# Twelve unit slots, four output buffers, and tile stores issued by ScalarE in a two-layer convolution kernel

## The edit

SyncE no longer issues `store_tile`; ScalarE does, after it has squared the second half of the tile's rows. The second part has twelve slots for loaded units; the four new ones lie in `mixed`, `sides`, `halves` and `halves_y`, tiles of the first part. Unit 8 is loaded after the last tile's DOWN step has read `mixed`, units 9 and 10 after the last matmul of the first part, unit 11 and later ones after the last rows are finished; each unit waits only for the tile of y1 that holds its rows. The output buffers go from eight to four: one in `both_weights`, three in `yst`. `stored` has four semaphores, and VectorE waits before the addition of unit u for the store of unit u-4.

```diff
--- before.py
+++ after.py
@@ -72,7 +72,8 @@
 WIN, STEP = 16, 14
 NWIN = (H - WIN) // STEP + 1
 UNITS = -(-NWIN // 2)
-UN = 8
+EARLY_U = 8
+UN = 12
 Y1_GAP = 17
 
 FIRST_PIECES = ((slice(0, 1), slice(0, CB // 2)), (slice(0, 1), slice(CB // 2, CB)), (slice(1, 2), slice(0, CB)))
@@ -146,15 +147,14 @@
 
         UC = 2 * W
         JP = J_OUT + 2
-        yin = [xs[2 * (s // 4)][:, (s % 4) * UC:(s % 4 + 1) * UC] for s in range(UN)]
+        yin = [xs[2 * (s // 4)][:, (s % 4) * UC:(s % 4 + 1) * UC] for s in range(EARLY_U)]
+        yin += [mixed[:, 0:UC], sides[:, 0:2 * UC].bitcast(F32), halves[:, 4 * UC:6 * UC].bitcast(F32),
+                halves_y[:, 0:UC]]
         u_parts = [xs[1][:, s * 2 * CB * JP:(s + 1) * 2 * CB * JP].bitcast(F16)
                    .rearrange("p (w h c j) -> p w h c j", w=2, h=2, c=CB) for s in range(4)]
         u_nrm = [halves[:, s * 2 * UC:(s + 1) * 2 * UC].bitcast(F32) for s in range(2)]
-        yout = [mixed[:, 0:UC], halves[:, 4 * UC:6 * UC].bitcast(F32), sides[:, 0:2 * UC].bitcast(F32),
-                halves_y[:, 0:UC], both_weights[:, 0:2 * UC].bitcast(F32)]
-        FREE_OUT = len(yout)
-        yout += [yst[:, s * UC:(s + 1) * UC] for s in range(Y_TILES)]
-        NO = len(yout)
+        yout = [both_weights[:, 0:2 * UC].bitcast(F32)]
+        yout += [yst[:, n % Y_TILES * UC:(n % Y_TILES + 1) * UC] for n in range(CHUNKS - Y_TILES, CHUNKS)]
         NB1 = 3 * P
         b1f, pos = [xs[2][:, n * NB1:(n + 1) * NB1] for n in range(2)]
 
@@ -198,7 +198,7 @@
             sem("first_hi_ready"), sem("first_lo_ready"), sem("first_split_ready"))
         u_split_ready, u_conv_done = sem("u_split_ready"), sem("u_conv_done")
         added = [sem(f"added{s}") for s in range(UN)]
-        stored = [sem(f"stored{s}") for s in range(NO)]
+        stored = [sem(f"stored{s}") for s in range(4)]
 
         def part_rows(t):
             return t.rearrange("p (a j) -> p a j", j=J_IN)
@@ -245,9 +245,14 @@
 
         def unit_loaded(u):
 
-            if u < UN:
-                return first_loaded[u // (UN // 2)], 16 * C
-            return yin_loaded[u % UN], 32 * (u // UN - 1) + 16 * len(windows(u))
+            if u < EARLY_U:
+                return first_loaded[u // (EARLY_U // 2)], 16 * C
+            before = u // UN - (u % UN < EARLY_U)
+            return yin_loaded[u % UN], 32 * before + 16 * len(windows(u))
+
+        def rows_tile(u):
+
+            return CHUNKS - TILES + min(2 * STEP * u + STEP * (len(windows(u)) - 1) + WIN - 1, H - 1) // (RB * A_T)
 
         def unit_added(u):
 
@@ -255,8 +260,8 @@
 
         def unit_stored(u):
 
-            twice = (u % NO == 0) + (u == UNITS - 1)
-            return stored[u % NO], 16 * (u // NO + 1 + twice)
+            twice = (u % 4 == 0) + (u == UNITS - 1)
+            return stored[u % 4], 16 * (u // 4 + 1 + twice)
 
         block = ctx.enter_context(nc.Block())
 
@@ -284,28 +289,20 @@
                 sp.dma_start(side[r][P_HALF:P].rearrange("p (h e) -> p h e", h=2),
                              both_halves[r][0:P_HALF, :, PS:]).then_inc(side_ready[r], 16)
 
-            def store_tile(n):
-
-                k, t = divmod(n, TILES)
-                s, q = n % Y_TILES, RB * A_T * t
-                tile = yst[:, s * SUB * PY:(s + 1) * SUB * PY]
-                sp.wait_ge(rows_ready, SUB * (n + 1))
-                rows = y1[k:k + 1, q:q + RB * A_T, :].rearrange("k (a r) w -> (k r) a w", r=RB)
-                rows = rows.rearrange("r a (c j) -> r c a j", c=CB)
-                rows = rows.rearrange("r c a j -> (r c) a j")
-                sp.dma_start(rows, tile.rearrange("p (a j) -> p a j", a=A_T)).then_inc(y_stored[s], 16)
-
             def load_channel(bank, c):
 
-                q = (c * (H + Y1_GAP) + UN * STEP * bank) * W
-                src = bass.AP(y1.tensor, y1.offset + q, [[W, WIN], [STEP * W, UN], [1, W]])
-                dst = xs[2 * bank][c::C, 0:UN // 2 * UC].rearrange("q (w e) -> q w e", w=UN)
+                q = (c * (H + Y1_GAP) + EARLY_U * STEP * bank) * W
+                src = bass.AP(y1.tensor, y1.offset + q, [[W, WIN], [STEP * W, EARLY_U], [1, W]])
+                dst = xs[2 * bank][c::C, 0:EARLY_U // 2 * UC].rearrange("q (w e) -> q w e", w=EARLY_U)
                 sp.dma_start(dst, src).then_inc(first_loaded[bank], 16)
 
             def load_unit(u):
 
                 s = u % UN
-                sp.wait_ge(*unit_added(u - UN))
+                if u >= UN:
+                    sp.wait_ge(*unit_added(u - UN))
+                if rows_tile(u) > rows_tile(u - 1):
+                    sp.wait_ge(*tile_stored(rows_tile(u)))
                 for w in windows(u):
                     q = STEP * (2 * u + w)
                     sp.dma_start(yin[s][:, w * W:(w + 1) * W],
@@ -332,8 +329,6 @@
 
                 ahead, part = divmod(m + LEAD, PARTS)
                 k, t = divmod(ahead, TILES)
-                if m % PARTS == UP and m >= PARTS:
-                    store_tile(m // PARTS - 1)
                 if ahead < CHUNKS:
                     stack_side(m + LEAD)
                     if 0 <= m < LEAD:
@@ -366,14 +361,17 @@
                     sp.wait_ge(*tile_stored(CHUNKS - TILES))
                     for bank in range(2):
                         load_channel(bank, NCH - 1)
-            store_tile(CHUNKS - 1)
-
-            for n in range(CHUNKS - Y_TILES, CHUNKS):
-                sp.wait_ge(*tile_stored(n))
-            for u in range(UN, UNITS):
+
+            sp.wait_ge(lo_ready, PARTS * (CHUNKS - 1) + DOWN + 1)
+            load_unit(EARLY_U)
+            sp.wait_ge(part_done, PARTS * CHUNKS)
+            load_unit(EARLY_U + 1)
+            load_unit(EARLY_U + 2)
+            sp.wait_ge(rows_ready, SUB * CHUNKS)
+            for u in range(EARLY_U + 3, UNITS):
                 load_unit(u)
-            for u in range(UNITS - NO, UNITS):
-                sp.wait_ge(*unit_stored(u))
+            for s in range(4):
+                sp.wait_ge(*unit_stored(UNITS - 4 + (s - UNITS) % 4))
 
         @block.gpsimd
         def _(pool):
@@ -564,6 +562,17 @@
                 after(act, squared, done - 1)
                 nc.scalar.activation(junk, y_rows(n, i), ACT.Square, bias=unlevel[:, k:k + 1],
                                      accum_out=ysq[:, done:done + 1]).then_inc(squared, 1)
+
+            def store_tile(n):
+
+                k, t = divmod(n, TILES)
+                s, q = n % Y_TILES, RB * A_T * t
+                tile = yst[:, s * SUB * PY:(s + 1) * SUB * PY]
+                act.wait_ge(rows_ready, SUB * (n + 1))
+                rows = y1[k:k + 1, q:q + RB * A_T, :].rearrange("k (a r) w -> (k r) a w", r=RB)
+                rows = rows.rearrange("r a (c j) -> r c a j", c=CB)
+                rows = rows.rearrange("r c a j -> (r c) a j")
+                act.dma_start(rows, tile.rearrange("p (a j) -> p a j", a=A_T)).then_inc(y_stored[s], 16)
 
             def high_weights(k):
                 act.wait_ge(wgain_ready, k + 1)
@@ -603,8 +612,10 @@
                         square_rows(n - 1, 1)
                     if part == UP and n >= 1:
                         square_rows(n - 1, 0)
+                        store_tile(n - 1)
             square_rows(CHUNKS - 1, 1)
             square_rows(CHUNKS - 1, 0)
+            store_tile(CHUNKS - 1)
 
             def split_unit(u):
                 v = u % UN
@@ -647,7 +658,7 @@
             def store_unit(u):
 
                 act.wait_ge(*unit_added(u))
-                out, q = yout[u % NO], 2 * STEP * u + 1
+                out, q = yout[u % 4], 2 * STEP * u + 1
                 if u == 0:
                     act.dma_start(y2[0:WIN - 1, :, :].rearrange("r c e -> (r c) e"),
                                  out[0:P - C, 0:W]).then_inc(stored[0], 16)
@@ -655,13 +666,13 @@
                                  out[C:P - C, W:]).then_inc(stored[0], 16)
                 elif len(windows(u)) == 2:
                     act.dma_start(y2[q:q + 2 * STEP, :, :].rearrange("(w r) c e -> (r c) w e", w=2),
-                                 out[C:P - C, :].rearrange("p (w e) -> p w e", w=2)).then_inc(stored[u % NO], 16)
+                                 out[C:P - C, :].rearrange("p (w e) -> p w e", w=2)).then_inc(stored[u % 4], 16)
                 else:
                     for half in range(2):
                         cols = slice(half * W // 2, (half + 1) * W // 2)
                         act.wait_ge(added[u % UN], u // UN + 1 + half)
                         act.dma_start(y2[q:H, :, cols].rearrange("r c e -> (r c) e"),
-                                     out[C:P, cols]).then_inc(stored[u % NO], 16)
+                                     out[C:P, cols]).then_inc(stored[u % 4], 16)
 
             act.wait_ge(vr_ready, 1)
             nc.scalar.activation(rt[:], vr[:], ACT.Sqrt, scale=-1.0).then_inc(rt_ready, 1)
@@ -871,7 +882,7 @@
                 cols = slice(b0 * W // 2, b1 * W // 2)
                 bank = 4 * (u % 2)
                 nc.vector.scalar_tensor_tensor(
```

(11 more changed lines are left out.)

## The program it belongs to

```python
def _gn(v, G=4, eps=1e-5):
    g = v.reshape(B_, G, C_ // G, H_, W_)
    m = jnp.mean(g, axis=(2, 3, 4), keepdims=True)
    s = jnp.var(g, axis=(2, 3, 4), keepdims=True)
    return ((g - m) / jnp.sqrt(s + eps)).reshape(v.shape)

# x is (8, 8, 1024, 1024) f32
x = x + _L0_conv_ref(_gn(x), L0_conv_w)                    # 13x13, depthwise, reflect padding
x = x + _L1_conv_ref(_gn(x), L1_conv_weight, L1_conv_bias) # 3x3, w = sign(w) * mean|w|, edge padding
```

## Where the time went without the edit

| what | value |
|---|---|
| median of 3 runs | 617.44 us |
| the profiled execution's own time | 621.14 us |
| its span on the slowest core (core 2) | 619.3 us |
| spans of the 8 cores | 609.1 to 619.3 us |
| busy: TensorE, VectorE, ScalarE, GpSimd | 86%, 81%, 66%, 21% |
| end of the first part's last matmul | about 391.6 us |
| first matmul of the second part | 398.1 us |
| VectorE's last addition ends | 613 us |

### One profiled run, no edit

How to read it: one execution, slowest core, us unless ns; L and a number is a source line. 1 busy time by engine, 2 the same in 40 slices (tenths; PEclk the granted TensorE clock), 3 DMA queues, 4 the chain that set the end, 5 groups by cost and what they waited for, 6 DMA issues and landing times.

```text
span 619.3 us, 7981 instructions; the slowest of 8 cores (609.1 to 619.3 us)
## 1 busy us (share of the span) xinstructions
PE 531.6 (86%) x2914; PEld 237.3 (38%) x2914; DVE 504.7 (81%) x583; ACT 410.4 (66%) x453; POOL 130.9 (21%) x69
## 2 busy tenths in 40 slices
PE   0009799999999999999999998599999789888895
PEld 0003234434443434434344333255555344444452
DVE  3789989889999799998799852698887677777794
ACT  0036847787877787877787854599766667666760
POOL 1035333333334333334342500000000000000000
PEclk9999989999999999999999999799999999999999
DMA  8985999999989999775569999939999999999986
GB/s 225 311 254 137 264 284 236 285 260 227 277 221 239 273 267 292 211 196 144 147 154 231 249 223 230 278 78 319 323 317 323 303 313 332 316 328 307 329 297 224
DMA packets 111595, 158.31 MB, mean 256 GB/s; under 512 B 5837, under 2 KB 84557, under 8 KB 111557
## 3 DMA queue, kind: packets, MB, share of 16 engines
q1 hardware_dynamic: 102624, 124.25, 75.6%
q10 hardware_dynamic: 8933, 33.56, 14.4%
HBM read 77.90 MB, written 67.11 MB: 234 GB/s over the span
## 4 chain that ended last, share of the span: by engine, by line
PE 51%; DMA 26%; DVE 10%; issue 4%; ACT 4%; SPq 3%; DVEq 0%; ACTq 0%
PE acc L423 33%; DMA x<-y 18%; PE acc L439 9%; PE acc L504 6%; DMA sides<-halves 5%; DMA x<-in_xb 3%; DVE halves L784 3%; SPq L267 2%; DVE xbn L705 2%; ACT halves L618 2%; PE acc L499 1%; PE acc L494 1%; ACT x L623 1%; DVE yst L797 1%; ACT x L630 1%
## 5 line engine op out<-in xcount | busy, mean ns | idle before, releaser
L423 PE MATMUL acc<-halves,both_weights 128*128 128x512 f16 x1152 | 264.2, 386 | 9.6 <-DVE both_weights L777 7.2
L504 PE MATMUL acc<-x,sign 128*128 128x512 f16 x584 | 177.0, 385 | 18.7 <-ACT x L644 15.6
L423 PEld LDWEIGHTS acc<-halves,both_weights 128*128 128x128 f16 x1152 | 109.5, 99 | 159.5 <-issue 30.0
L856 DVE TENSOR_TENSOR x<-halves,x 128x2048 f16<-128x2048 f32 (+2 forms) x39 | 84.0, 2155 | 36.4 <-ACT x L623 36.1
L784 DVE SCALAR_TENSOR_TENSOR halves<-x,gain,halves 128x1040 f16<-128x1040 f32 x64 | 94.4, 1476 | 17.0 <-ACT halves L548 16.9
L618 ACT ACTIVATE halves<-x,shift_n,gain_y 128x2048 f32<-128x2048 f32 (+1 forms) x35 | 72.4, 2067 | 46.7 <-DMA x<-y 46.2
L797 DVE SCALAR_TENSOR_TENSOR yst<-acc,unscale,halves_y 128x1024 f32<-128x1024 f32 x64 | 81.7, 1277 | 17.7 <-PE acc L441 11.1
L391 POOL TENSOR_TENSOR mixed<-x 128x1040 f32<-128x1040 f32 x32 | 64.6, 2019 | 140.8 <-DVE halves L784 130.4
L705 DVE BATCH_NORM_STATS2 xbn<-x 128x6 f32<-128x508 f32 (+1 forms) x128 | 79.2, 667 | 16.0 <-DMA x<-in_xb 15.7
L556 ACT ACTIVATE halves_y<-acc,level,unscale 128x1024 f32<-128x1024 f32 x32 | 38.5, 1204 | 72.5 <-PE acc L423 37.9
L565 ACT ACTIVATE square_buf<-yst,unlevel 128x1024 f16<-128x1024 f32 x64 | 72.7, 1136 | 18.1 <-DVE yst L797 18.1
(11 more groups left out here) (87 smaller groups left out, 379.8 us busy)
## 6 DMA issues: line engine op xcount, KB each, us to landing
x<-y SPq DMA_DIRECT2D x73, 512.0 KB, 22.2
y<-yst SPq DMA_DIRECT2D x32, 1024.0 KB, 7.5
x<-in_xb SPq DMA_DIRECT2D x56, 520.0 KB, 7.2
sides<-halves SPq DMA_DIRECT2D x96, 130.0 KB, 5.1
y<-yst ACTq DMA_DIRECT2D x12, 896.0 KB, 11.8
x<-in_xb SPq DMA_DIRECT2D x8, 585.0 KB, 7.2
y<-halves ACTq DMA_DIRECT2D x5, 896.0 KB, 12.6
y<-sides ACTq DMA_DIRECT2D x5, 896.0 KB, 14.0
```

What stands on the lines that cost most here:

```text
L423: mm = nc.tensor.matmul(sums(part)[:, a:a + 4, :], wt[k % 2][:, w:w + P], part_rows(src[r])[:, a:a + 4, j:j + J_OUT], start=starts and j = ...
L504: mm = nc.tensor.matmul(out, wt, src[:, c0 + tap - 1:c1 + tap - 1, 1:1 + J_OUT], start=first, stop=last)
L856: nc.vector.tensor_tensor(dst[:, ws, 1, cs, 1:1 + J_OUT], src, dst[:, ws, 0, cs, 1:1 + J_OUT], ALU.subtract).then_inc(ready, 1)
```

## Measured

New time over old: 0.9814, so faster.

The kernel after takes 605.88 us (median of 5 runs, 604.9 to 606.26). The ratio to before is 0.9814 (95% interval 0.98 to 0.9827): 11.5 us less than 617.44. It was timed a second time beside the last experiment, 0.9817 (0.9786 to 0.9849). In some executions of these kernels the cores of one die run at a lower clock and take 40 us longer or more; no time given here is of such an execution.

The account below looks back on a forecast made before the run. The prediction took transfers to set the second part's pace, with DMA engines 0.98 busy at 316 GB/s. Its sum was 617.4 - 13.3 (early loads) + 1 (costs) = 605 us, range 596 to 614 us.

Parts of the forecast that it names:

- that term: Second part: units 8 to 11 load earlier, taking 4.2 MB out of the saturated stretch, 13.3 us less.
- room for this: Second part: TensorE's floor allows the gain, 35 units at 6.2 instead of 5.28 us, 32 us.
- I give 1 us to the costs: Tile stores on ScalarE: 16 us of issues; delays and freed side copies cancel within 2 us; 1 us added.
- 98% busy: First part, where tile stores move to ScalarE: TensorE is 98% busy, so delays and side-copy gain cancel within 2 us.
- Four output buffers: just under the transfers' pace: Second part: addition, store issue and landing take 22 us for four units, 5.5 us each, against 6.2 us.
- The prediction's way to slower: Second part: stores land in 20 us, four buffers take 6.85 us a unit, +23 us, 628 us; chance of slower 0.09.

Follow-up runs that it names:

- the last experiment: The kernel after with all twelve slots and a fifth output buffer made from room left in sides and square_buf: 603.2 us, ratio 0.9764.

## Looking back

### Why the prediction was right, and where terms of its sum missed

**The outcome, 605.9 us for a forecast of 605.** Main cause: of what is loaded for the second part, four units (4.2 MB) no longer fall into the stretch from about 410 us on, in which the DMA engines are busy all the time at some 320 GB/s a core, but into the 40 us around the boundary of the two parts. When the four loads were held back until the first units had been added, all else as after, the kernel took 616.4 us, and the second part 211.0 us instead of 200.3 on the mean of the eight cores (the "mean core" below). Depth is not the cause: that kernel has the same twelve slots, and it waited for loads as before.

**The size of that term** was given as 13.3 us (4.2 MB at 316 GB/s). Taking this head start of four units away cost 10 us on the slowest core and 11.1 on the mean core. In the windows 3.7 MB of the 4.2 had moved, which at 320 GB/s is 11.6 us. The twelfth slot alone was worth 4.0 us on the mean core, for 3.3 us by the same rule. The prediction also said that TensorE leaves room for this, 32 us, from 35 units at 6.2 instead of 5.28 us. The room was smaller: the 37 units, the last of half size, at 5.28 us are 193 us, an estimate, of the 212.9 us that the second part took, so 20 us; it was enough for the 13.3, but not by much. In the kernel with twelve slots and five output buffers, TensorE idles for 2.5 us of the second part on the mean core (14.7 before, 4.1 after).

**"I give 1 us to the costs" of the moved tile stores: wrong, in sign.** With the stores moved to ScalarE and nothing else changed the kernel took 613.6 us, 3.6 us less than before. The prediction weighed ScalarE's issue time against side copies (the small DMAs that put side columns where TensorE needs them) that queue behind stores, and set them equal. The issues took 0.37 us in 29 of 32 cases on the slowest core, less than the 0.51 us assumed, but the last three took 17.3 us, which makes 28 us instead of 16 (23 on the mean core). Little of it was on the path: 2 us at the start of the second part, on that core alone. A cost that the prediction did not have was bigger: with the stores moved the first part's last rows wait some 7 us for the store of an earlier tile. TensorE's waits for side copies fell from 5.9 to 2.3 us a core. The trace of before had it: side copies that stood 6.79 and 8.99 us in SyncE's queue right behind a store. "98% busy" hid it: on core 2 that holds from 100 to 340 us (235.4 of 240 us), but from 340 to 380 us TensorE was busy for only 36.9 of 40 us on the mean core, and for 40.0 with the stores moved. The Trainium skill ("DMA: Bandwidth & Descriptors", section "Issuing engines are not separate DMA queues") says that starting DMAs from several engines only saves the sequencer's time, which is usually small relative to the DMA. The traces agree that throughput stays: 319 against 316 GB/s between 480 and 520 us. The sequencer's time was not small here: SyncE's sequencer spent 107.5 us on the 96 side copies before and 57.7 with the stores moved, and the move was worth 3.6 us.

**The two halves were taken as separate terms; they are not.** Slots and buffers without the moved stores gave 4.1 us (a median of 614.6 us, the mean core at 604.1), the moved stores alone 3.6, both together 11.5. What the trace shows of it is mainly the queue again. With the stores on SyncE the loads of the four early units stand behind tile stores: units 9 to 11 were issued 8 us later than in the kernel after, and the last of them had landed at 422.2 instead of 409.3 us. In the two stretches from 380 and from 400 us that kernel moved 256 and 285 GB/s, against 264 and 331 after; the difference, 1.1 MB, is 3.4 us at 320 GB/s, an estimate, and the mean core lacks 3.2 us of what the two halves gave alone (7.1 and 2.2, against 12.5 together). Part of this may be that kernel's own: its last tile's store comes behind three of the early loads in program order and was issued 7 us later than in the kernel before, and no run has it elsewhere. Room is scarcer too: between 380 and 400 us the DMA engines of before were 1.00 busy on the mean core, and with the stores moved alone 0.78; the prediction had looked at 400 to 420 us only.

The rest is evenness. With slots and buffers alone the slowest core was 7.2 us over the mean, against 5.2 and 6.1 in the two timings of the kernel after, 4.1 before and 3.0 with the stores moved alone. In the eight profiled executions the core of a pair of neighbours that began the second part first also ended first, in 32 pairs of 32; its lead grew from 3 to 5 us into 9.5 to 13.7 with the slots alone, and from 1.6 to 3.8 us into 8.6 to 12.1 in the second profile of the kernel after. The two cores' deviations from the mean ran against each other in these two kernels (correlation -0.80 and, after, -0.68 and -0.72), before (-0.58 and, timed again, -0.44) and with twelve slots and five buffers (-0.70), though not with the stores moved alone (-0.13), without the head start (+0.48) or with eleven slots and five buffers (+0.48). That a pair divides a common bandwidth fits most of this, but no run here stops one core of a pair, so it is an inference, and why some kernels do not show it stays open. The Trainium skill ("HBM Reference", section "Specifications (TRN2)") states that the two cores of a pair share a domain's bandwidth.

**"Four output buffers: just under the transfers' pace": wrong, though by little.** The sum was a round of 22 us for four units (addition, issue of the store, landing), 5.5 us each, held against the 6.2 us of the transfers. But with units loaded ahead the pace is for a long while TensorE's, 5.28 us, and the stores landed in 16.3 us, not 14.4, which makes the round 24 us or 5.9 us a unit. VectorE waited 17 us a core for output buffers (mean of eight), mostly in short waits: on core 4 there were 27, none over 2.3 us. On average 2 us of them are for the last tile's store, whose buffer is needed at the fourth unit where it was the seventh before. A fifth buffer beside the twelve slots took 2.7 us off the mean core and gave 603.2 us against 606.6. Without the head start four buffers were hardly waited for, 2 us at most on any core: it is the early loads that bring the limit to light. The prediction's way to slower, stores that take 20 us to land and a kernel of 628 us, did not come.

**The sum, as measured:** stores moved, -3.6; twelve slots and four buffers without the head start, +2.0 on top (their intervals overlap, so that could be nothing); the head start of four units, -9.9; together -11.5 us. The forecast had +1, 0 and -13.3, together -12.3. The mechanism of the main term was right. That the total came within 1 us of the forecast is luck: a gain of 3.6 us that was read as a cost of 1, and a gain that was read 3.4 us too high, cancelled.

### What to carry to other kernels

In a stretch where the DMA engines never rest, deeper prefetch is worth nothing by itself; count instead the bytes that an extra buffer lets you move into a stretch where they do rest, and check that the stretch is free all the way, not in one window. Before calling a queue change neutral, look in the issuing engine's own queue for small, urgent copies, and for the new early loads, standing behind big stores. Before taking differences from one profile, see whether its execution was a usual one: that of the kernel before was 3.9 us longer on the mean core than its other executions. When loads stop being the wait, the output buffers are next, so reckon their round with the landing time of the new, fuller queue.

### What the runs showed of the hardware

- Throughput under full load hardly depends on who waits: in each 40 us from 440 to 560 us every kernel moved 314 to 326 GB/s a core (mean of the cores) with the DMA engines 0.98 to 1.01 busy, whether ScalarE waited 45 us a core for loads, as before, or 2.5, as after.
- An issue itself can hold its engine. In the kernel after ScalarE's tile stores took 0.37 us to issue as a rule and 5.0 to 6.5 us for the last three on core 7. Busy DMA engines alone do not do it: between 440 and 560 us, where they never rest, ScalarE's stores on this core took 0.4 us or less to issue. Nor does a tile store that has not landed in the same queue: the three stood behind one, but so did that of 358.48 us, which took 0.37 us. What does is not shown. The second store of unit 0, issued into the burst of loads, took 10.64 us in the kernel with five buffers and twelve slots (core 6):

```profile
405.94 1.60 ACTq L667 DMA_DIRECT2D y<-both_weights  x1
407.58 10.64 ACTq L669 DMA_DIRECT2D y<-both_weights  x1
```

- A stall of TensorE cost more than its length. In the kernel after, TensorE was busy 0.90 us of the 5 from 422 us, with unit 3's addition waiting for its buffer, and the granted clock of the next 5 us was 0.66, a mix of 2.4 and 1.2 GHz: eight matmuls took 3.25 us instead of 1.75.

```profile
422.00:427.00 5.00, 0.90 (x7) 0.35 (x4) 1.81 (x1) 1.56 (x1) 0.00 (x0) 1.00 1.00 342
427.00:432.00 5.00, 4.31 (x17) 1.87 (x18) 5.00 (x4) 4.02 (x4) 0.00 (x0) 0.66 0.93 238
432.00:440.00 8.00, 8.00 (x51) 4.23 (x49) 6.96 (x5) 7.27 (x9) 0.00 (x0) 1.00 0.99 296
```
